# Keys and values from rounded parts, keys of two batches in one product, two pieces of work given to GpSimd

## The edit

Keys and values are now three products of rounded parts each, as in the ffn, with the context and the two weights split into hi and lo parts. The parts live in the ffn's weight buffers. Context is loaded for two batches at a time (the host lays it out so), and one pass over the keys' weights makes 128 of the 256 key channels for both batches of a pair; the keys' PSUM place moves from the bank of the queries to the bank "low[1]", which also takes the weighted values. GpSimd splits the context and applies the first norm, whose roots it takes for two batches at once. TensorE's and VectorE's order of steps changes with that: the transposes of group 1 go ahead of the weighted values, keys follow values, and group 2's transposes come before those of the rows. The loop is unrolled by 8, x is loaded 7 batches ahead. A few one-time splits of the weights and of the first context are added at the start.

```diff
-    for b in range(-5, 8):
-        body(b, b % 4)
-    with eng.Fori(2, B // 4 - 2) as i:
-        for s in range(4):
-            body(4 * i + s, s)
+    for b in range(-7, 8):
+        body(b, b % 8)
...
+        c_hi = pairs_of(sh.hi[0][0]) + pairs_of(sh.hi[1][0])
+        c_lo = pairs_of(sh.lo[0][0]) + pairs_of(sh.lo[1][0])
+        wk_in, wv_in = halves_of(sh.raw[2])
+        wk_hi, wv_hi = halves_of(sh.hi[2][0])
+        wk_lo, wv_lo = halves_of(sh.lo[2][0])
...
+        k_ps = sh.low[:, 1, 0:2 * S].rearrange("p (b t) -> p b t", b=2)
         o_ps = sh.low[:, 1, :].rearrange("p (g t) -> p g t", t=P)
...
             def load_ctx(b, s):
-                wait(sp, v_done, b - 3)
-                sp.dma_start(ct[s % 4][:, :, :], ctx_in[b].rearrange("(c p) t -> p c t", p=P)
-                             ).then_inc(c_ld[s % 4], 16)
+                wait(sp, clo_done, pair(b - 2, s))
+                sp.dma_start(ct[s // 2 % 2][:, :, :, :],
+                             ctx_in[pair(b, s)]).then_inc(c_ld[s // 2 % 2], 16)
...
+            def first_roots(b, s):
+                k = s // 2 % 2
+                pool.wait_ge(stats1, b + 2)
+                pool.tensor_tensor(rs1[k][:, :, 1], mv1[k][:, :, 1], epsc[:, :], ALU.add).then_inc(eps1, 1)
+                pool.wait_ge(eps1, pair(b, s) + 1)
+                pool.tensor_tensor(rs1[k][:, :, 0], rs1[k][:, :, 1], ppow[:, :], ALU.pow).then_inc(rstd1, 1)
...
+            def norm_in(b, s):
+                k = s // 2 % 2
+                ready, used = count(pool, pair(b, s) + 1), count(pool, b - 1)
+                pool.wait_ge(par0, 4)
+                pool.wait_ge(rstd1, ready)
+                wait(pool, t_done, used)
+                pool.tensor_scalar(xn[s % 2][:, :], xt[s % 8][:, :], mv1[k][:, s % 2, 0:1], rs1[k][:, s % 2, 0:1],
+                                   ALU.subtract, ALU.mult).then_inc(xn_done, 1)
+
+            def ctx_hi(b, s):
+                loaded, used = count(pool, 16 * rounds(b, s, 4)), count(pool, b - 6)
+                pool.wait_ge(par0, 4)
+                pool.wait_ge(c_ld[s // 2 % 2], loaded)
+                wait(pool, v_done, used)
+                pool.tensor_copy(c_hi[s // 2 % 4], ct[s // 2 % 2][:, :, :, :]).then_inc(chi_done, 1)
+
+            def ctx_lo(b, s):
+                pool.wait_ge(chi_done, pair(b, s) + 1)
+                pool.tensor_tensor(c_lo[s // 2 % 4], ct[s // 2 % 2][:, :, :, :], c_hi[s // 2 % 4].bitcast(fp32),
+                                   ALU.subtract).then_inc(clo_done, 1)
...
-                if live(b - 1):
-                    residual(b - 1, s - 1)
-                if live(b + 4):
-                    inverse_root(b + 4, s + 4, stats1, mv1, rs1, eps1, rstd1)
                 if live(b + 3):
-                    keep_residual(b + 3, s + 3)
-                if live(b - 1):
-                    inverse_root(b - 1, s - 1, stats2, mv2, rs2, eps2, rstd2)
-                    second_norm(b - 1, s - 1)
+                    norm_in(b + 3, s + 3)
+                if s % 2 == 0:
+                    if live(b - 1):
+                        residual(b - 1, s - 1)
+                    if live(b + 4):
+                        first_roots(b + 4, s + 4)
+                    if live(b - 1):
+                        inverse_root(b - 1, s - 1, stats2, mv2, rs2, eps2, rstd2)
+                        second_norm(b - 1, s - 1)
+                    if live(b + 6) and not (isinstance(b, int) and b == -6):
+                        ctx_hi(b + 6, s + 6)
+                else:
+                    if live(b + 2):
+                        keep_residual(b + 2, s + 2)
+                    if live(b - 1):
+                        residual(b - 1, s - 1)
+                    if live(b + 3):
+                        keep_residual(b + 3, s + 3)
+                    if live(b - 1):
+                        inverse_root(b - 1, s - 1, stats2, mv2, rs2, eps2, rstd2)
+                        second_norm(b - 1, s - 1)
+                    if live(b + 5) and not (isinstance(b, int) and b == -5):
+                        ctx_lo(b + 5, s + 5)
...
+            def project_q(b, s):
+                pe.wait_ge(xT_done, b + 1)
+                if isinstance(b, int) and b == 0:
+                    pe.wait_ge(wq_ld, 16)
                 for m in range(DC):
                     for c in range(DC):
-                        last = pe.matmul(front[:, o + m, :], w[:, c, m * P:(m + 1) * P], src[:, c, :],
+                        last = pe.matmul(front[:, m, :], wq_s[:, c, m * P:(m + 1) * P], xT[s % 2][:, c, :],
                                          start=c == 0, stop=c == DC - 1)
-                return last
-
-            def project_qk(b, s):
-                pe.wait_ge(xT_done, b + 1)
-                if isinstance(b, int) and b == 0:
-                    project(wq_s, xT[0], 0).then_inc(qk_done, 1)
-                    return
-                pe.wait_ge(c_ld[s % 4], 16 * rounds(b, s, 4))
-                project(wq_s, xT[s % 2], 0)
-                project(wk_s, ct[s % 4], DC).then_inc(qk_done, 1)
-
-            def first_keys():
-                pe.wait_ge(c_ld[0], 16)
-                pe.wait_ge(wqk_ld, 16 * 2)
-                project(wk_s, ct[0], DC)
+                last.then_inc(q_done, 1)
+
+            def project_k(h, s):
+
+                m = s % 2
+                if isinstance(h, int) and h == 0:
+                    pe.wait_ge(wlo_done, 1)
+                pe.wait_ge(clo_done, pair(h, s) + 1)
+                wait(pe, ke_done, h)
+                wait(pe, oT_done, h - 3)
+                parts = [(w, x, c) for c in range(DC) for w, x in ((wk_hi, c_hi), (wk_hi, c_lo), (wk_lo, c_hi))]
+                for n, (w, x, c) in enumerate(parts):
+                    last = pe.matmul(k_ps, w[:, c, m * P:(m + 1) * P], x[s // 2 % 4][:, c, :, :],
+                                     start=n == 0, stop=n == len(parts) - 1)
+                last.then_inc(k_done, 1)
...
             def scores(b, s):
-                pe.wait_ge(qkT_done, b + 1)
+                pe.wait_ge(qT_done, b + 1)
+                pe.wait_ge(ke_done, b - s % 2 + 2)
...
+                    pe.wait_ge(wlo_done, 2)
+                pe.wait_ge(clo_done, pair(b, s) + 1)
+                parts = [(x, w, c) for c in range(DC) for x, w in ((c_hi, wv_hi), (c_hi, wv_lo), (c_lo, wv_hi))]
+                for n, (x, w, c) in enumerate(parts):
+                    last = pe.matmul(v_ps, x[s // 2 % 4][:, c, s % 2, :], w[:, c, :],
+                                     start=n == 0, stop=n == len(parts) - 1)
                 last.then_inc(v_done, 1)
 
             def weigh_values(b, s):
                 pe.wait_ge(v1_done, b + 1)
                 wait(pe, oT_done, b)
+                pe.wait_ge(ke_done, b + 4 if below(b, B - 3) else B)
...
-                    first_keys()
                 if live(b + 1):
                     scores(b + 1, s + 1)
                 if live(b + 2):
                     transposes(b + 2, s + 2)
                 if live(b):
                     probs_T(b, s, 0)
+                    probs_T(b, s, 1)
                 if live(b - 1):
                     weigh_values(b - 1, s - 1)
-                if live(b):
-                    probs_T(b, s, 1)
                 if live(b + 2):
-                    project_qk(b + 2, s + 2)
+                    project_q(b + 2, s + 2)
                 if live(b - 1):
                     outputs_back(b - 1, s - 1)
-                if s == 2 and live(b - 3) and below(b, B):
+                if s % 4 == 2 and live(b - 3) and below(b, B):
                     logits(b - 3)
                 if live(b + 1):
                     project_v(b + 1, s + 1)
+                if live(b + 3):
+                    project_k(b + 3, s + 3)
+                if live(b):
+                    probs_T(b, s, 2)
                 if live(b - 2) and below(b, B + 1):
                     rows_T(b - 2, s - 2)
                 if live(b):
                     probs_T(b, s, 3)
-                    probs_T(b, s, 2)
...
-            def norm_in(b, s):
-                dve.wait_ge(rstd1, b + 1)
-                wait(dve, t_done, b - 1)
-                dve.tensor_scalar(xn[s % 2][:, :], xt[s % 4][:, :], mv1[s % 2][:, 0:1], rs1[s % 2][:, 0:1],
-                                  ALU.subtract, ALU.mult).then_inc(xn_done, 1)
-
-            def queries_and_keys(b, s):
-                dve.wait_ge(qk_done, b + 1)
-                wait(dve, s_done, b - 1)
-                if isinstance(b, int) and b == 0:
+                dve.wait_ge(x_ld[s % 8], 16 * rounds(b, s, 8))
+                wait(dve, xn_done, b - 3)
+                dve.bn_stats(st1[s % 2][:, :], xt[s % 8][:, :]).then_inc(var1, 1)
+                ready = count(dve, b + 1)
+                dve.wait_ge(v1_made, 5)
+                dve.wait_ge(var1, ready)
+                dve.bn_aggr(mv1[s // 2 % 2][:, s % 2, :], st1[s % 2][:, :]).then_inc(stats1, 1)
+
+            def queries(b, s):
```

(223 more changed lines are left out.)

## The computation

```python
# x, ctx: 128 batches x 128 rows x 256, fp32; 16 heads of 16 channels
x = x + cross_attention(layernorm(x), ctx)   # q from x; k and v from ctx; relative bias; softmax
x = x + ffn(layernorm(x))                    # router, 16 experts, shared expert

def cross_attention(query, ctx):
    q, k, v = query @ Wq + bq, ctx @ Wk + bk, ctx @ Wv + bv        # split in 16 heads
    scores = einsum('bhqd,bhkd->bhqk', q, k) / 4 + rel_emb[:, i - j + 124]
    return einsum('bhqk,bhkd->bhqd', softmax(scores), v)
```

## Baseline

| | |
|---|---|
| median of 3 runs | 2780.99 us (2780.98 to 2781.53) |
| profiled execution, its own time | 2781.27 us |
| profiled span | 2779.5 us, granted clock 0.998 |
| busy over the span: PE, DVE, ACT, POOL | 98%, 67%, 55%, 45% |
| chain that ended last: PE, DVE, issue | 80%, 13%, 6% |

### Its profile

The page is one execution under the profiler, slowest core; times in us unless marked ns, Lnnn a source line. Parts: engine busy times, 40 slices in busy tenths (PEclk is TensorE's granted clock), DMA queues, the critical chain, the costliest instruction groups (busy, mean ns, idle before and its releaser), DMA issues.

```text
span 2779.5 us, 68166 instructions
## 1 busy us (share of the span) xinstructions
PE 2714.8 (98%) x22036; PEld 2328.9 (84%) x22036; DVE 1872.0 (67%) x6920; ACT 1539.6 (55%) x3850; POOL 1238.7 (45%) x1435
## 2 busy tenths in 40 slices
PE   8999999999999999999999999999999999999998
PEld 6777777777777777888888888888888888888887
DVE  8999999999999998676444445555555555555553
ACT  6888888888888888433333333333333333333332
POOL 3444444444444444000000026666666666666664
PEclk9999999999999999999999999999999999999999
DMA  3222222222222222423322234444444444444433
GB/s 114 79 79 79 79 77 77 81 79 80 79 77 78 81 79 85 142 91 104 102 91 91 91 99 82 82 84 83 82 84 84 84 84 83 83 84 83 84 61 42
DMA packets 222833, 235.12 MB, mean 85 GB/s; under 512 B 22000, under 2 KB 201584, under 8 KB 222576
## 3 DMA queue, kind: packets, MB, share of 16 engines
q1 hardware_dynamic: 172720, 165.61, 18.9%
q0 software_dynamic: 49152, 67.14, 14.7%
q10 hardware_dynamic: 832, 0.53, 0.1%
HBM read 130.44 MB, written 102.76 MB: 84 GB/s over the span
## 4 chain that ended last, share of the span: by engine, by line
PE 80%; DVE 13%; issue 6%; DVEq 0%; POOL 0%; ACT 0%; DMA 0%; ACTq 0%; POOLq 0%
PE bank L1036 38%; PE high L1057 20%; PE high L395 7%; DVE sc L673 4%; PE bank L371 4%; PE low L414 3%; DVE qk L660 3%; PE low L336 2%; PE low L1021 2%; PE low L330 1%; PE high L405 1%; DVE att L687 1%; DVE xn L647 1%; DVE st L634 1%; DVE nmax L673 1%
## 5 line engine op out<-in xcount | busy, mean ns | idle before, releaser
L548 ACT ACTIVATE pr<-sc,nmax 128x128 f32<-128x128 f32 x2048 | 651.5, 396 | 0.0
L1036 PE MATMUL bank<-xhi,whi 128*128 128x512 f32 x1536 | 605.3, 394 | 0.6 <-issue 0.5
L1036 PE MATMUL bank<-xhi,wlo 128*128 128x512 f32 x1536 | 598.3, 390 | 0.0
L1036 PE MATMUL bank<-xlo,whi 128*128 128x512 f32 x1536 | 597.9, 389 | 0.0
L980 POOL DMA_INDIRECT out<-yo,idx x256 | 423.1, 1653 | 304.7 <-DVE yo L1335 200.9
L673 DVE CUSTOM_DVE_ANT_0 sc<-bank,nbias 128x128 f32<-128x128 f32 x2048 | 460.4, 285 | 23.8 <-issue 17.7
L1146 ACT ACTIVATE nbias<-bank 128x512 f32<-128x512 f32 x384 | 229.0, 596 | 441.1 <-PE bank L1036 440.9
L960 POOL DMA_INDIRECT inp<-normed_rows,idx x256 | 279.7, 1092 | 428.4 <-DVE xlo L1296 315.0
L1317 DVE TENSOR_TENSOR hlo<-nbias,hhi 128x512 fp32r<-128x512 f32 x384 | 265.9, 693 | 270.2 <-ACT hhi L1152 270.2
L1152 ACT ACTIVATE hhi<-nbias 128x512 fp32r<-128x512 f32 x384 | 242.9, 632 | 360.6 <-DVE nbias L1310 360.5
L1057 PE MATMUL high<-whi,hlo 128*128 128x256 f32 x1520 | 430.1, 283 | 0.0
(11 more groups left out here) (105 smaller groups left out, 4097.3 us busy)
## 6 DMA issues: line engine op xcount, KB each, us to landing
xt<-in_x SPq DMA_DIRECT2D x128, 128.0 KB, 2.1
ct<-in_ctx SPq DMA_DIRECT2D x128, 128.0 KB, 2.1
x_rows<-x SPq DMA_DIRECT2D x128, 128.0 KB, 1.7
normed_rows<-x SPq DMA_DIRECT2D x128, 128.0 KB, 1.7
normed_rows_transposed<-x2T SPq DMA_DIRECT2D x128, 128.0 KB, 1.7
inp<-normed_rows_transposed SPq DMA_DIRECT2D x32, 512.0 KB, 5.2
res<-x_rows SPq DMA_DIRECT2D x32, 512.0 KB, 4.7
out<-yo SPq DMA_DIRECT2D x32, 512.0 KB, 3.3
```

The source lines that it names most:

```text
L548: act.activation(pr[s % 2][:, g, j, :], sc[s % 2][:, g, j, :], ACT.Exp, bias=nmax[s % 2][:, g, j:j + 1], scale=-1.0).then_inc(exp_done[g], 1)
L1036: last = pe.matmul(bank[:, :], w[k][ws][:, c * F + f * P:c * F + (f + 1) * P], x[s][:, c, :], start=m == 0, stop=m == len(parts) - 1)
```

## A guess before measuring

TensorE was taken to set the attention stage's pace, VectorE close behind. 8.45 less 0.33 and about 0.15 gives near 7.97 us a batch; 128 batches save about 61 us, start returns some 4: 2724 us, range 2685 to 2765.

## Timing with the edit

Slower: a run takes 0.7% more time than it did.

The changed kernel takes 2800.97 us (median of 4 runs, 2797.07 to 2805.65) against 2781.06 us beside it: a ratio of 1.007, with an interval of 1.0058 to 1.0082. It is slower by 0.7%, where 2724 us was forecast. The profiled execution took 2805.65 us.

The account below looks back on a forecast made before the run.

Parts of the forecast that it names:

- TensorE's products get shorter by 0.33 us a batch: Attention stage: fp32 keys and values (1.04 and 1.05 us) become six rounded products each, about 0.88 us with the tail.
- VectorE comes to 7.42 us a batch: Attention stage: VectorE, at 7.83 us, loses the first norm, 0.41 us; the keys' two passes stay about 0.87 us together.
- GpSimd takes about 6.4 us a batch and stays below the pace: Attention stage: from 4.08 us, GpSimd adds a 1.2 us norm and half of two 1.4 us splits, saving 0.3 of roots.
- A batch takes near 7.97 us, and the longer start gives back some 4: Attention stage: 8.45 us less 0.33 of products and about 0.15 of waits; the longer start costs some 4 us once.
- Over 128 batches that saves about 61 us: Whole attention stage: the fall from 8.45 to near 7.97 us a batch, taken over 128 batches, saves about 61 us.
- Slower above all if GpSimd's ring of work passes 8.5 us a batch, at about 2800 us: Attention stage: GpSimd's residual, statistics and second norm hold up VectorE and TensorE; chance of any slower outcome 0.08.

## Looking back

### Why the prediction was wrong

The main cause of the outcome is the attention loop, unrolled over 8 batches instead of 4. At the jumps back to the top of the larger loop TensorE and VectorE stop for about 3 us. That they wait for instructions there is inferred: the profile shows no other cause, instruction queues move bytes inside the larger loop (1.26 and 0.43 MB in 600 us) and none inside the loop of 4, and the stops go when the steps stand in sequence. With only these two engines' programs written out without a loop, and all else of the change kept, the kernel took 2714.8 us instead of 2801.0: the 13 jumps cost 86 us. With the larger loop alone, put into the kernel before, that kernel went from 2782.4 to 2848.4 us. Without the jumps of these two engines the change is faster, by 2.4%. The changed kernel with a loop of 4 was not run.

- *TensorE's products get shorter by 0.33 us a batch.* Held, and a little more. Without the jumps the six products for the keys take 0.73 us and the six for the values 0.80. TensorE is then busy for 589.6 us in 600, and at 63.5 / 8 = 7.94 us a batch that is 7.80 us of each. Before it was 578.1 us in 600; at the 8.51 us between scores that is 8.20, so 0.40 us went. (The forecast had 8.45 and 8.14 from 71 batches in 600 us; by the starts of the scores it is 70.5.)
- *VectorE comes to 7.42 us a batch.* Slightly low: without the jumps it is busy for 575.5 us in 600, or 7.61 a batch. The two passes over the keys take 538 ns each instead of the 475 ns of the old ones. It did not set the pace.
- *GpSimd takes about 6.4 us a batch and stays below the pace.* Held: 449.2 us in 600 without the jumps is 5.94 a batch. The norm takes 1.22 us; the two halves of a split, for two batches, 0.61 and 1.28 us.
- *A batch takes near 7.97 us, and the longer start gives back some 4.* The batch held only without the jumps, at 7.94 us. The first scores start at 16.61 us instead of 11.76.
- *Over 128 batches that saves about 61 us.* This is the step that failed. It multiplied a batch's saving by the number of batches and put the loop's jumps at nothing, though the diff shows a body twice as long. In the changed kernel's trace the 13 blocks of eight batches that begin with a jump take 913.6 us together; with the two programs written out they take 825.6. The difference, 88 us, is 6.8 us for each jump and outweighs the saving.
- *Slower above all if GpSimd's ring of work passes 8.5 us a batch, at about 2800 us.* The time came out there by chance, in another way. In the changed kernel GpSimd waits for VectorE's statistics and outputs, and with GpSimd's work kept and the jumps of TensorE and VectorE gone the kernel ran at 2714.8 us.

What a jump costs can be read from one of them: TensorE stands for 3.21 us at the top of the loop and 1.18 us a little further on; the granted clock, 1.00 before the stop, is 0.50 between 584 and 588 us (1.2 GHz of 2.4), and 32 products that took 1.08 us before take 1.94 us. This block of eight took 70.75 us, 7.2 more than one without a jump, so by estimate about 4.4 us of it are pauses and some 2.8 the slow clock and what waits on it.

The Trainium skill, "Runtime: NRT & Kernel Launch", section "Instruction fetch mechanics", says that instructions are prefetched in sequence and that a taken branch to a target outside what is held stops the engine until it has been fetched. The trace agrees: 3.2 us of "issue" at the top of the larger loop, and 0.4 at most on TensorE where all five engines' steps stand in sequence, although one instruction queue alone still moves 1.00 MB in 600 us. The loop of 4 before the change moves no instruction bytes in such a stretch and has no such pause. What the engines hold at a jump stays open in one point: with the larger loop alone in the kernel before, TensorE passed four of the 13 jumps without a stop. The clock's fall agrees with the Trainium skill, "TensorE: Matmul & The Clock Gate", Part 1, by which an idle array goes to half clock: here it was 1.00 before the 3.21 us stop and 0.50 behind it.

TensorE written out alone gave only 29 of the 86 us, 2772.1 us: VectorE's jump was then the stop that counts, with about 3.1 us at the first step of its loop. That two stops at the same place overlap, and that taking away one shows the other, is the reading that fits both runs; VectorE written out alone was not run.

How large a body each engine can hold was not measured: a body of 4 batches brought no stops, one of 8 did, on TensorE and on VectorE.

### What to carry to other kernels

An unroll factor in a diff is a cost of its own: look in the old trace whether instruction queues move bytes inside the loop, and ask whether the longer body will still be held; the larger loop alone, put into the old kernel, shows it. If it is not held, price every jump on every engine near the critical path (here 3 us of wait, often a second shorter one, and a half clock behind them on TensorE), or write the program out in sequence. Extrapolate a per-batch saving over the batches only after pricing the loop's edge.

### What the runs showed that was not expected

With the programs of all five engines written out for 128 batches, TensorE never waited more than 0.4 us on "issue" in the middle of the attention stage, and the kernel took 2715.8 us, while a loop with a body of 8 batches lost about 85 us. The two engines' jumps did not share that loss evenly: 29 us went with TensorE's jumps, 57 us more with VectorE's after them; what TensorE's cost without VectorE's was not run.

The same larger loop did not stop TensorE at every jump: in the kernel before it passed four of 13 without a stop, and there the block of eight batches cost 2.5 to 2.7 us more than without a jump, instead of 4.6 to 7.6.
